# Tiles of the mixture of experts by two tables: full tiles of chunks 0 to 5 first, the last chunk's scatters among them

**Trace summary.** How to read it: one execution, slowest core, us unless ns; L and a number is a source line. 1 busy time by engine, 2 the same in 40 slices (tenths; PEclk the granted TensorE clock), 3 DMA queues, 4 the chain that set the end, 5 groups by cost and what they waited for, 6 DMA issues and landing times. The chain is left out here.

```text
span 1802.3 us, 25465 instructions
## 1 busy us (share of the span) xinstructions
PE 1273.1 (71%) x5905; PEld 897.3 (50%) x5906; DVE 1461.0 (81%) x2756; ACT 866.3 (48%) x1722; POOL 1164.7 (65%) x790
## 2 busy tenths in 40 slices
PE   6557576757658557567666666656799999999782
PEld 2334344435435434444443444543577777777551
DVE  3899999999999999999999999953355555555597
ACT  4657466455655655646655645412233333333232
POOL 1646656569759848848956967846355555555698
PEclk9777788789779678678888967766899999999996
DMA  8012012013103202302301310239655555555676
GB/s 284 24 36 82 1 32 69 30 47 122 49 27 110 82 9 98 111 1 81 119 18 42 121 43 26 71 121 372 198 165 162 166 166 166 163 168 163 252 243 211
DMA packets 114665, 200.56 MB, mean 111 GB/s; under 512 B 16914, under 2 KB 76564, under 8 KB 114580
## 3 DMA queue, kind: packets, MB, share of 16 engines
q1 hardware_dynamic: 93556, 133.48, 24.1%
q0 software_dynamic: 21024, 66.09, 10.3%
HBM read 124.80 MB, written 74.71 MB: 111 GB/s over the span
## 5 line engine op out<-in xcount | busy, mean ns | idle before, releaser
L887 POOL TENSOR_TENSOR dbu<-dtu,bb 128x1024 f32<-128x1024 f32 x256 | 603.6, 2358 | 305.8 <-DVE hc L975 301.3
L966 DVE TENSOR_TENSOR_SCAN h<-da_ps,carry,dbu 128x512 f32<-128x512 f32 x512 | 627.2, 1266 | 32.3 <-ACT da_ps L811 25.5
L811 ACT ACTIVATE da_ps<-dt,a_neg 128x512 f32<-128x512 f32 x512 | 348.8, 681 | 331.9 <-DVE h L966 330.1
L703 PE MATMUL cb_ps<-bc,sel 128*128 128x512 bf16 x256 | 118.2, 462 | 403.8 <-DVE hc L975 403.8
L1410 POOL DMA_INDIRECT results<-g,place x224 | 214.9, 960 | 204.1 <-issue 124.5
L714 PE MATMUL y_ps<-identity,hc 128*128 128x128 f32 x2048 | 343.9, 324 | 0.0
L714 PEld LDWEIGHTS y_ps<-identity,hc 128*128 128x128 f32 x2048 | 308.6, 170 | 39.6 <-issue 24.7
L975 DVE TENSOR_TENSOR hc<-h,cb_ps 128x1024 f32<-128x1024 f32 x256 | 307.7, 1202 | 6.4 <-PE cb_ps L703 3.0
L703 PEld LDWEIGHTS cb_ps<-bc,sel 128*128 128x128 bf16 x256 | 26.4, 103 | 518.3 <-DVE hc L975 503.8
L1305 PE MATMUL ps<-wgu,gT 128*128 x896 | 234.0, 384 | 0.8 <-DVE gT L1525 0.8
L406 POOL DMA_INDIRECT expert_rows<-x,rows_at x192 | 193.9, 1010 | 60.3 <-issue 40.8
(11 more groups left out here) (174 smaller groups left out, 1808.1 us busy)
## 6 DMA issues: line engine op xcount, KB each, us to landing
xg<-expert_rows SPq DMA_DIRECT2D x224, 160.0 KB
bb<-b_rows SPq DMA_DIRECT2D x128, 256.0 KB, 3.3
wgu<-results SPq DMA_DIRECT2D x32, 768.0 KB, 4.4
wgu<-guT_d SPq DMA_DIRECT2D x8, 1024.0 KB
expert_rows<-pads POOLq DMA_DIRECT2D x2, 2560.0 KB, 10.5
xT<-xT_d SPq DMA_DIRECT2D x8, 512.0 KB, 4.0
xr<-x_d SPq DMA_DIRECT2D x8, 512.0 KB, 5.1
x_rows<-x SPq DMA_DIRECT2D x8, 512.0 KB
```

Of the source, the lines that this page charges most:

```text
L703: pe.matmul(cb_ps[:], sel[:, NST + n:NST + n + 1].to_broadcast([4 * BC, P]), bc3[:, par, :], start=True, stop=True).then_inc(cb_full, 1)
L811: act.activation(da_ps[:, m, :], dt[:, par, mt, :], ACT.Exp, scale=a_neg[:, mt, n:n + 1]).then_inc(da_full, 1)
L887: pool.tensor_tensor(dbu[:, s % 2], dtu[:, MH * half:MH * (half + 1), :], bb[:, n, :].unsqueeze(1).to_broadcast([P, MH, CH]), ALU.mult).th ...
L966: ve.tensor_tensor_scan(h[:, s % HR, m, :], da_ps[:, m, :], dbu[:, s % 2, m, :], carry[:, n, m0 + m:m0 + m + 1], ALU.mult, ALU.add).then_i ...
```

**Starting point.**

- median of 3 runs: 1801.44 us (1801.07 to 1801.52)
- profiled execution, its own time / its span: 1804.16 / 1802.3 us
- busy share of the span: PE 71%, VectorE 81%, ScalarE 48%, GpSimd 65%
- last scan task of VectorE starts: 1198.7 us
- first weight load issued by SyncE: 1203.57 us
- the 28 operations of the table on VectorE: 1237.72 to 1247.96 us
- last scatter of GpSimd starts: after 1260.9 us
- a loop iteration of 8 tiles (TensorE, 1307.66 to 1321.91): 14.25 us
- first addition of the last stage on GpSimd / its last: 1693.1 / 1792.9 us
- four output tiles on GpSimd in the last stage (1712.44 to 1725.30): 12.86 us

**Reference program.**

```python
# x: (1, 4096, 256) f32
def attn(x):                                   # a Mamba block, inner size 512, 16 states
    x_in, z = split(x @ W_in.T)
    u  = silu(causal_conv(x_in, W_conv) + b_conv)
    dt = softplus(u @ W_dt.T + b_dt)
    B, C = u @ W_B.T, u @ W_C.T
    h  = exp(dt * A) * h_prev + dt * B * u     # a scan over the 4096 positions
    y  = sum_n(h * C)
    return (y * silu(z)) @ W_out.T

def ffn(x):                                    # 32 experts (gate/up 256 wide, down 128 x 256), top 6
    shared = (silu(x @ sg.T) * (x @ su.T)) @ sd.T          # the shared expert, every token
    p   = softmax(x @ router.T)
    top = top_k(p + bias, 6)                   # the chosen experts of each token
    w   = p[top] / sum(p[top])
    return sum_over_top(w * down(silu(gate(x)) * up(x))) + shared

x = layernorm(x + attn(x))
x = layernorm(x + ffn(x))
```

**Change tried.** The tiles are now given by two tables. Table A has 112 tiles that are all full, made from the counts of chunks 0 to 5 alone, which are taken during the last chunk of the scan; it is worked out at the start of VectorE's part behind the scan. Table B has the other 112, and is worked out from the final counts in pieces, in the steps of tiles 4 to 9. Both become a row by two transposes on TensorE and a copy, with no trip through HBM. The tile stage now waits only for the scatters of the first six chunks; four scatters of the last chunk are issued ahead of the tiles, and one after every third tile until tile 59. The loop is split in two, with the waits for table B and for all scatters between the halves. The shared expert of all eight chunks comes after the tiles. The weights are laid out by partition by the host, so that each load reads one contiguous stretch per partition.

```diff
+NA = (((NCH - 2) * CH * TOPK - E * (P - 1)) // P) // 8 * 8
...
-    (PE_STEPS, {18: [("OUT", 0)], 19: [("OUT", 1)], 23: [("RX", AGAIN), ("RX", AGAIN + 1)],
+    (PE_STEPS, {9: [("TOTAL", SIDE)], 18: [("OUT", 0)], 19: [("OUT", 1)], 23: [("RX", AGAIN), ("RX", AGAIN + 1)],
                 25: [("LG", SIDE + AGAIN + 1)], 28: [("RK", SIDE + AGAIN)]}),
...
-    (VE_STEPS, {20: [("OUT", 0)], 21: [("OUT", 1), ("STATS", 0)], 27: [("LG", SIDE + AGAIN + 1)],
+    (VE_STEPS, {11: [("COUNT", SIDE)], 20: [("OUT", 0)], 21: [("OUT", 1), ("STATS", 0)], 27: [("LG", SIDE + AGAIN + 1)],
...
-EPILOGUE = ([("GT", m) for m in range(KI)] + [("OUT", 0), ("OUT", 1)] + [("RX", 0), ("RX", 1), ("LG", 1), ("RK", 0)]
+EPILOGUE = ([("GT", m) for m in range(KI)] + [("OUT", 0), ("OUT", 1), ("ROW", 0)] + [("RX", 0), ("RX", 1), ("LG", 1), ("RK", 0)]
...
+        if kind == "COUNT":
+            ve.wait_ge(self.px_full[b], i + 1)
+            ve.tensor_copy(self.count_a[:], self.banks[b][:, 0:E]).then_inc(self.px_free[b], 1)
+        elif kind == "OUT":
...
-        def pipeline(eng, step, peeled=1):
+        def pipeline(eng, step, peeled=1, between=None):
             for i in range(8 * peeled):
                 step(i, i % 8)
-            with eng.Fori(peeled, NTILE // 8) as k:
-                for r in range(8):
-                    step(8 * k + r, r)
+            for first, end in ((peeled, NA // 8), (NA // 8, NTILE // 8)):
+                with eng.Fori(first, end) as k:
+                    for r in range(8):
+                        step(8 * k + r, r)
+                if end == NA // 8 and between is not None:
+                    between()
...
-            for c in range(EARLY):
-                load_x(sp, c)
-            gu_d = A["guT"].rearrange("e (k p) n -> p e k n", p=P)
-            d_d = A["dT"].rearrange("e p n -> p e n")
             for e in range(0, E, 4):
-                sp.dma_start(wgu[:, e:e + 4], gu_d[:, e:e + 4]).then_inc(s_w, 16)
-                sp.dma_start(wd[:, e:e + 4], d_d[:, e:e + 4]).then_inc(s_w, 16)
+                sp.dma_start(wgu[:, e:e + 4], A["guT"][:, e:e + 4]).then_inc(s_w, 16)
+                sp.dma_start(wd[:, e:e + 4], A["dT"][:, e:e + 4]).then_inc(s_w, 16)
             after.store_rows(sp, last_q, last_par)
-            sp.wait_ge(tab_ready, 1)
-            for a in range(2):
-                sp.dma_start(tab_d[a].rearrange("(c p) -> p c", p=P), tab_i[:, a, :],
-                             allow_slow_non_contiguous=True).then_inc(tab_stored, 16)
-            sp.wait_ge(tab_stored, 32)
-            sp.dma_start(tab_row[:, :, LAG:], tab_d.unsqueeze(0)).then_inc(tab_back, 16)
-            sp.wait_ge(tab_back, 16)
+            sp.wait_ge(tab_back, 1)
             for par in range(2):
-                sp.wait_ge(after.scattered[par], 16 * TS * TOPK * NCH // 2 + 16)
+                sp.wait_ge(after.scattered[par], 16 * TS * TOPK * (NCH - 2) // 2 + 16)
             first_rows = []
...
                     sp.sem_inc(after.seen, 1)
                     wait(sp, places_done, i - XR + 1)
                     sp.dma_start(xg[:, r % XR, :], rows_d[bass.ds(first_rows[r], P), :]).then_inc(xg_landed[r % XR], 16)
-                if isinstance(i, int) and EARLY <= i < NCH:
+                if isinstance(i, int) and i < NCH:
                     load_x(sp, i)
-            pipeline(sp, step)
+            def rest():
+                sp.wait_ge(tab_back, 2)
+                for par in range(2):
+                    sp.wait_ge(after.scattered[par], 16 * TS * TOPK * NCH // 2 + 16)
+            pipeline(sp, step, between=rest)
...
+            def rows_of_table(out, full):
+                pe.wait_ge(tab_ready, full)
+                for a in range(2):
+                    mm = pe.transpose(out[:, a * P:(a + 1) * P], tab[:, 4 + a:5 + a], ident[:])
+                return mm
             for u in EPILOGUE:
+                if u[0] == "ROW":
+                    pe.wait_ge(after.px_free[0], last_use(u))
+                    rows_of_table(px[0:1, 0, 0:2 * P], 1).then_inc(after.px_full[0], 1)
+                    continue
...
-            transposed(0)
-            for c in range(EARLY):
-                shared(c, c + 1 < EARLY)
-
-            pe.wait_ge(dn_added, EARLY)
             pe.wait_ge(s_w, 16 * 2 * (E // 4))
-            pe.wait_ge(tab_back, 16)
+            pe.wait_ge(tab_back, 1)
...
+                    if isinstance(i, int) and i == ROW_AT:
+                        rows_of_table(row_ps, 2)
...
-            pipeline(pe, step)
+            pipeline(pe, step, peeled=2, between=lambda: pe.wait_ge(tab_back, 2))
             pe.wait_ge(y_done, NTILE)
-            transposed(EARLY)
-            for c in range(EARLY, NCH):
+            transposed(0)
+            for c in range(NCH):
...
-            for m in range(TS * TOPK):
+            LEAD, EVERY = 4, 3
+            for m in range(LEAD):
                 after.pool_task(pool, ("SCATTER", m), last_q, last_par)
             def step(i, r):
+                if isinstance(i, int) and i % EVERY == EVERY - 1 and LEAD + i // EVERY < TS * TOPK:
+                    after.pool_task(pool, ("SCATTER", LEAD + i // EVERY), last_q, last_par)
...
-            pipeline(pool, step)
+            pipeline(pool, step, peeled=8)
...
+            def tile_expert(part):
+                if part == 0:
+                    then(ve.tensor_scalar(BOTH, INC, tile_no[:, 0:1], None, ALU.is_le))
+                    then(ve.tensor_reduce(tab[:, 2:3], BOTH, AX.X, ALU.add))
+                    then(ve.tensor_scalar(LE, EXC, tile_no[:, 0:1], None, ALU.is_le))
+                    then(ve.tensor_tensor(LE, LE, BOTH, ALU.subtract))
+                else:
+                    then(ve.tensor_tensor(LE, LE, V, ALU.mult))
+                    then(ve.tensor_reduce(tab[:, 3:4], LE, AX.X, ALU.add))
+                    then(ve.tensor_scalar(tab[:, 1:2], tile_no[:, 0:1], float(P), -1.0, ALU.mult, ALU.add))
+            def table_a():
+                then(ve.tensor_copy(cnt_i[:], after.count_a[:]))
+                then(ve.tensor_scalar(cnt_i[:], cnt_i[:], P.bit_length() - 1, None, ALU.arith_shift_right))
+                then(ve.tensor_copy(N_, cnt_i[:]))
+                then(ve.tensor_tensor_scan(INC, onef[:, 0:E], N_, 0.0, ALU.mult, ALU.add))
+                then(ve.tensor_tensor(EXC, INC, N_, ALU.subtract))
+                then(ve.tensor_scalar(taken[:], EXC, -1.0, float(NA), ALU.mult, ALU.add))
+                then(ve.tensor_scalar(taken[:], taken[:], 0.0, None, ALU.max))
+                then(ve.tensor_tensor(taken[:], taken[:], N_, ALU.min))
+                then(ve.tensor_scalar(V, EXC, -float(P), None, ALU.mult))
+                then(ve.tensor_tensor(V, V, after.region[:], ALU.add))
+                tile_expert(0)
+                tile_expert(1)
+                then(ve.tensor_copy(tab[:, 4:5], tab[:, 2:3]))
+                ve.tensor_tensor(tab[:, 5:6], tab[:, 1:2], tab[:, 3:4], ALU.add).then_inc(tab_ready, 1)
+            tiles = INC[:, E - 1:E]
+            def table_b(part):
+                if part == 0:
+                    then(ve.tensor_scalar(cnt_i[:], C, float(P - 1), None, ALU.add))
+                    then(ve.tensor_scalar(cnt_i[:], cnt_i[:], P.bit_length() - 1, None, ALU.arith_shift_right))
+                    then(ve.tensor_copy(N_, cnt_i[:]))
+                    then(ve.tensor_tensor(N_, N_, taken[:], ALU.subtract))
+                elif part == 1:
+                    then(ve.tensor_tensor_scan(INC, onef[:, 0:E], N_, 0.0, ALU.mult, ALU.add))
+                    then(ve.tensor_tensor(EXC, INC, N_, ALU.subtract))
+                    then(ve.tensor_scalar(V, INC, -float(P), None, ALU.mult))
+                    then(ve.tensor_tensor(V, V, C, ALU.add))
+                    then(ve.tensor_tensor(V, V, after.region[:], ALU.add))
+                elif part == 2:
+                    tile_expert(0)
+                elif part == 3:
+                    tile_expert(1)
+                    then(ve.tensor_tensor(tab[:, 1:2], tab[:, 1:2], tab[:, 3:4], ALU.add))
+                    then(ve.tensor_scalar(tab[:, 0:1], tile_no[:, 0:1], tiles, None, ALU.is_lt))
+                elif part == 4:
+                    then(ve.tensor_scalar(tab[:, 1:2], tab[:, 1:2], -float((E - 1) * CAP), None, ALU.add))
+                    then(ve.tensor_tensor(tab[:, 1:2], tab[:, 1:2], tab[:, 0:1], ALU.mult))
+                    then(ve.tensor_scalar(tab[:, 4:5], tab[:, 2:3], float(E - 1), None, ALU.min))
+                    ve.tensor_scalar(tab[:, 5:6], tab[:, 1:2], float((E - 1) * CAP), None, ALU.add).then_inc(tab_ready, 1)
+                else:
+                    b_tiles = beyond[:, NA:]
+                    then(ve.tensor_scalar(b_tiles, b_tiles, tiles, -1.0, ALU.subtract, ALU.subtract))
+                    then(ve.tensor_scalar(b_tiles, b_tiles, 0.0, float(P), ALU.max, ALU.mult))
+            def into_row(src, at, size):
+                for a in range(2):
```

(90 more changed lines are left out.)

**Outcome.** About level: a run takes 0.38% less time than it did.

The changed kernel takes 1795.13 us, median of 7 runs (1793.41 to 1796.05), against 1801.44 (1799.98 to 1802.16); the ratio is 0.9962, with a 95% interval of 0.9953 to 0.9971. It is 6.3 us faster. The profiled execution of after had a span of 1791.6 us, against 1802.3 us before. That execution was the fastest of its seven and the profiled one before was slower than its median by 2.7 us, so the two profiles lie 4.4 us further apart than the medians; 1.8 us of it is the scan, which the change hardly touches and which ended at 1198.7 instead of 1200.5. So I compare stage by stage.

What follows compares the result with a forecast made beforehand. Weight loads on SyncE, then the table's trip through HBM, bound the start, then TensorE paces tiles and GpSimd fills the end. Gaining 29 us and giving back 5, 2 and 2 makes -20: 1781 us, range 1766 to 1794.

Steps and rivals of the forecast that it cites:

- The first tile at 1249 instead of 1278 us, 29 us gained: Between scan and tiles: with the weights moving until 1249 us, the first tile starts then instead of 1278, gaining 29 us.
- 17.8 MB were priced at 376 GB/s: Behind the scan: weights, scatters and about 1.3 MB more take 47 us from about 1202, so until 1249.
- The table's trip, the last scatters and two shared chunks leave the path: Between scan and tiles: the 14.76 us table trip, last chunk's scatters and two shared chunks go, leaving VectorE's routing and weights.
- Table B costs 5 us and the second loop 2: In six early tiles, table B's 9 us, partly hidden by VectorE's slack, costs 5 us; second loop entry about 2.
- The scatters among the tiles fit beside GpSimd's stores: In the tile stage: the extra scatters fit beside GpSimd's stores, with no cost in the sum.
- The shared chunks cost 2 us in the last stage: In the last stage: eight shared chunks instead of six, 11.4 us each against GpSimd's 12.8; only the start late, 2 us.
- The sum: Over the whole kernel: -29 + 5 + 2 + 2 = -20 us, giving 1781 us.
- the shared chunks limit the last stage: Part of the opposing case: with crowded first tiles and TensorE's lower clock, over 30 us returned, 1808 us; slower 0.04.

Runs made afterwards that it cites:

- another execution of the same code up to the last stage: The kernel before with ScalarE's silu one chunk less ahead of its normalisations in the last stage: 1807.60 us, ratio 1.0028.
- with the ring broken: The changed kernel with ScalarE's silu one chunk further ahead of its normalisations in the last stage: 1788.53 us, ratio 0.9921.

**Why the prediction was right about the first tile and wrong about the time.**

The prediction was 1781 us, with a range of 1766 to 1794. The kernel took 1795.1 us: faster, as forecast, but by 6.3 us where 20 were forecast, and outside the range. The main cause is the last stage, in which the results are added and normalised with the shared expert beside them. It takes 129.5 us instead of 118.8, which is 10.7 us given back where 2 were forecast. 7.8 of them come from a ring of waits: GpSimd's reciprocal root releases ScalarE's normalisation of a group, the silu of the next shared chunk stands behind that in ScalarE's queue, VectorE's product waits for the silu, and behind the product stand the sums for which GpSimd's next root waits. One number in the code shows it: with ScalarE's silu of the shared expert put one chunk further ahead of its normalisations, the changed kernel took 1788.5 us instead of 1795.1, and the last stage 121.7 us. The opposite edit made to the kernel before, silu one chunk less ahead and nothing else, made it slower, from 1801.8 to 1807.6 us, and its last stage went from 118.8 to 125.7 us.

Point by point:

- **The first tile at 1249 instead of 1278 us, 29 us gained: right about the time, too high for the gain.** It began at 1248.75 instead of 1277.11 (1278 was the second tile). Counted from the end of the scan, which differed by 1.8 us in the two profiles, it is 26.5 us. Part of that is chance: the profiled execution of before took 2.7 us more than its median, and in another execution of the same code up to the last stage the stretch from scan to first tile took 73.8 us and not 76.6, with the table's way to HBM at 12.3 us and not 14.8. Against that one the gain is 23.7 us. The time of 1249 has luck in it too: 17.8 MB were priced at 376 GB/s, or 47 us. From 1200 to 1248.75 us the DMA engines moved 397 GB/s on average, so about 19.4 MB; the higher rate of the new layout (422 GB/s from 1220 to 1240 us) and the loads that the price left out nearly cancelled.
- **The table's trip, the last scatters and two shared chunks leave the path: right, and the new weight layout counts only with them.** With the new weight layout alone the kernel took 1799.4 us instead of 1801.8 (ratio 0.9976 to 0.9999), because the last chunk's scatters, of which the last landed at 1267.7 us, held the tiles. With everything but the layout the first tile was 55.4 us behind the scan instead of 50.1, and the kernel took 1799.7 us instead of 1795.1.
- **Table B costs 5 us and the second loop 2: right in the sum, table B's term near, the loop's not seen.** The tiles took 413.3 us instead of 406.4, so 6.9 more. 5.7 of it are lost by tile 16, 4.8 of them from tile 4 to tile 11, where the chain of waits lies on VectorE, which works on table B, and TensorE waits up to 2.3 us for it. The entry into the second loop shows no cost: the iteration that ends there took 14.32 us, like those around it. Table B was not taken out by itself, so a share of the scatters and of the loads of x in the 5.7 us is not ruled out.
- **The scatters among the tiles fit beside GpSimd's stores: borne out.** From tile 16 to tile 56, with thirteen of them, the kernel after took 72.1 us and the one before 71.6, so they cost at most 0.6 us there.
- **The shared chunks cost 2 us in the last stage: here the prediction failed.** It compared how long a shared chunk takes on its own, 11.4 us, with GpSimd's 12.8 us for four output tiles, and took it that the faster of two streams costs nothing. Their load was priced, but not the order in which ScalarE serves them. For the work itself the price was nearly right: with the ring broken, the last stage is 2.9 us longer than before, and GpSimd waits 3.9 us at its first root, where before it did not wait. But in the changed kernel the silu of the next chunk stands in ScalarE's queue behind the normalisation of the last group, and that closes a ring whose turn is 13.8 us, longer than the work of any engine in it and than the 12.86 us that four output tiles took before. GpSimd falls from 38.75 busy us in 40 to 35.11 and VectorE from 38.62 to 30.48. The change itself showed it: VectorE's product went from chunk `j // TS + EARLY` to `j // TS + 1`, one less with EARLY = 2, but ScalarE's loop from `GR // TS * (g + 1) + EARLY + 1` to `GR // TS * (g + 1) + 1`, two less.
- **The sum.** With the terms as the profiles have them, it is -26.5 + 6.9 + 2.9 + 7.8 = -8.9 us. The medians are 6.3 us apart. Most of the 2.6 us between may be the slow table trip in the profiled execution of before: with the gain of 23.7 us the sum is -6.1 us. Two executions do not show that it is so. Of the 14.1 us between forecast and result, then, 8.7 are the last stage, and most of the rest is the gain at the first tile, which was smaller than 29 by 2.5 us in the two profiles and by 5.3 against the other execution.

The outcome was named on the other side only as "the shared chunks limit the last stage", with two chunks of 11.4 us as its price; they do not limit it by their amount.

**What to carry to other kernels.**

When a stage has several engines working round a loop, a balance of busy times tells only that it can run at the pace of the fullest one; for each engine that serves two streams in one queue, write down what stands in front of what, and follow it round to see whether a turn closes on itself. When a prologue is taken away, every offset that counted on it must be moved by the same amount, in every engine's program, and the sign that one was missed is a stage in which no engine is full and each waits a fixed time in every turn. When several things hold the same start (here weights, scatters and a table), what one of them is worth is seen only when the others are gone: the weight layout alone gave 2.3 us at the median, with none of it seen at the first tile, and it was worth 4.6 with scatters and table moved away. And a stage time of one profile is one draw: look at the same stage in another run with the same code before you book a gain of 2 or 3 us in it.

**What the runs showed of the hardware.**

With weights in contiguous stretches of 8 and 4 KB per partition in place of 1 KB rows, the DMA engines moved 422 instead of 376 GB/s in the same 20 us window (372 with everything of the change but the layout), and the 16 issues took SyncE 22.6 us (1200.49 to 1223.13) in place of 48.5 (1203.57 to 1252.06). The first of them went out in about 0.5 us each and the later ones took up to 5.6 us; from about 1204 us on the DMA engines were busy for 90% of the time or more. The Trainium skill, "DMA: Bandwidth & Descriptors", section "Where 436 GB/s comes from", puts the ceiling of the SBUF ports at 435 GB/s and says that for HBM to SBUF the HBM side, about 358 GB/s, binds; this single core, with scatters to HBM in the same window, went past the second figure in both layouts and stayed below the first, and here the measurement decides.

TensorE's granted clock from 1720 to 1760 us was 1.00 before and with the ring broken, which is the upper of its two levels (2.4 GHz), and 0.96 with the ring. In the turn shown above TensorE was busy for 1.03 us of the 3.3 us ahead of the sixteen down matmuls of a shared chunk; from 1726.0 to 1731.4 the mean granted clock was 0.70, so part of that stretch ran at 1.2 GHz, and the matmuls took 5.3 us. In the next turn TensorE had waited 0.9 us, the clock stayed at 1.00 and they took 3.7. The two turns took 13.95 and 13.72 us, so the clock is not what made them long.
